# Column attention: first pair's normalisation and projections moved into the gated product before it, second pair's projections into the first sequence, row sums' widening moved by one group

**Profile.** One profiled execution on the slowest core, in us unless ns is written; L12 is line 12 of the kernel. 1 busy time (PEld: TensorE's weight loads), 2 busy tenths in 40 slices (PEclk: granted clock), 3 DMA queues, 4 the chain that ended last, 5 costly groups with the idle time before them and its releaser, 6 DMA issues. The chain is left out here.

```text
span 1752.4 us, 43496 instructions
## 1 busy us (share of the span) xinstructions
PE 1676.7 (96%) x15560; PEld 1090.1 (62%) x15560; DVE 1342.6 (77%) x2369; ACT 1305.6 (75%) x4472; POOL 1121.3 (64%) x1012
## 2 busy tenths in 40 slices
PE   8998899999989999999899999899999989999999
PEld 5664677775657777554444444577776557777655
DVE  5556898984778988456789887889885678898654
ACT  5445788887358888745799998788887538888863
POOL 5556999992579999703322221899995378999730
PEclk9999999999999999999899999999999999999999
DMA  3001111103011110201665553111102102110111
GB/s 91 2 2 43 27 31 26 26 20 88 13 37 26 32 26 20 56 15 35 124 102 100 104 94 59 48 26 32 26 20 56 52 12 44 26 32 20 44 31 42
DMA packets 67309, 74.90 MB, mean 43 GB/s; under 512 B 13380, under 2 KB 50968, under 8 KB 65048
## 3 DMA queue, kind: packets, MB, share of 16 engines
q1 hardware_dynamic: 67096, 72.13, 19.3%
HBM read 28.08 MB, written 10.49 MB: 22 GB/s over the span
## 5 line engine op out<-in xcount | busy, mean ns | idle before, releaser
L536 POOL TENSOR_TENSOR rsum<-pa,pb 128x512 f32<-128x512 f32 x256 | 325.6, 1292 | 63.8 <-DVE pa L452 42.3
L908 ACT ACTIVATE ffn_prob<-sc,ffn_nmax 128x128 f32<-128x128 f32 x928 | 326.7, 387 | 4.1 <-DVE ffn_nmax L824 4.1
L993 POOL TENSOR_TENSOR ffn_prob<-ffn_prob,ffn_rden 128x512 f32<-128x512 f32 x256 | 265.2, 1057 | 52.0 <-DVE ffn_rden L839 44.5
L545 POOL TENSOR_TENSOR rsum<-rsum,ffn_rnt 128x512 f32<-128x512 f32 x256 | 261.4, 1042 | 8.0 <-ACT ffn_rnt L930 5.7
L462 DVE TENSOR_TENSOR pb<-proj,tab 128x512 f32<-128x512 f32 x236 | 161.9, 686 | 85.8 <-ACT rn L506 85.4
L908 ACT ACTIVATION_READ_ACCUMULATOR ffn_prob<-sc,ffn_nmax 128x1 f32 x928 | 210.3, 227 | 0.0
L442 PE MATMUL pt<-ident,rsum 128*128 128x128 f32 x960 | 154.2, 284 | 10.4 <-POOL rsum L545 7.7
L442 PEld LDWEIGHTS pt<-ident,rsum 128*128 128x128 f32 x960 | 100.7, 141 | 91.8 <-ACT ffn_ptb L916 70.5
L824 DVE TENSOR_REDUCE ffn_nmax<-sc 128x4 f32<-128x512 f32 x232 | 148.6, 682 | 11.8 <-PE sc L723 8.5
L473 DVE TENSOR_REDUCE ffn_ss<-rn 128x16 f32<-128x1024 f32 x128 | 154.7, 1209 | 0.0
L452 DVE TENSOR_TENSOR pa<-proj,tab 128x512 f32<-128x512 f32 x236 | 150.9, 681 | 0.0
(11 more groups left out here) (322 smaller groups left out, 4348.7 us busy)
## 6 DMA issues: line engine op xcount, KB each, us to landing
ffn_v<-ffn_v SPq DMA_DIRECT2D x128, 128.0 KB, 2.3
column_ks<-qk_parts SPq DMA_DIRECT2D x64, 128.0 KB, 4.0
rn<-Y SPq DMA_DIRECT2D x32, 128.0 KB, 2.3
qk_parts<-column_hi SPq DMA_DIRECT2D x64, 64.0 KB, 1.6
qk_parts<-column_lo SPq DMA_DIRECT2D x64, 64.0 KB, 1.6
column_qs<-qk_parts SPq DMA_DIRECT2D x32, 128.0 KB
column_qs<-qk_parts SPq DMA_DIRECT2D x64, 64.0 KB
rn<-Y SPq DMA_DIRECT2D x32, 127.5 KB, 2.4
```

What stands on the lines that cost most here:

```text
L536: pool.tensor_tensor(K.sm[:, r, w], K.m1[:, r, w], K.m2[:, r, w], ALU.add).then_inc(S.f_sum, 1)
L545: pool.tensor_tensor(heads(K.sm[:, r, w]), heads(K.sm[:, r, w]), K.rnt[:, r, w * HEADS:(w + 1) * HEADS].unsqueeze(2).broadcast_to([P, HEAD ...
L908: ins = act.activation(K.prob[:, r, e, k], score_banks(i)[e][:, tokens(k)], ACT.Exp, bias=K.nmax[:, r, e, k:k + 1], accum_out=K.den[:, r, ...
L993: pool.tensor_tensor(K.prob[:, r, e], K.prob[:, r, e], K.rden[:, r, e].unsqueeze(2).broadcast_to([P, 4, P]), ALU.mult).then_inc(S.f_pn, 1)
```

**Timings so far.**

- time, median of 3 runs: 1757.11 us (1752.05 to 1757.42)
- the profiled execution: 1754.2 us, span 1752.4 us
- PE busy: 1676.7 us, 96% of the span
- DVE busy: 1342.6 us, 77%
- ACT busy: 1305.6 us, 75%
- POOL busy: 1121.3 us, 64%
- granted TensorE clock, mean: 0.993 of full speed
- column attention's block: from about 812.8 us

**Computes.**

```python
def attn_b(x, Wq, bq, Wk, bk, Wv, bv, Wo, bo):        # the column attention
    HEADS, H, dh = 16, 128, 8
    N, L, _ = x.shape                                  # 16 sequences of 256 tokens
    Q, K, V = (x @ Wq + bq, x @ Wk + bk, x @ Wv + bv)
    Q, K, V = (t.reshape(N, HEADS, L, dh) for t in (Q, K, V))
    scale = np.float32(1.0 / np.sqrt(H))
    scores = jnp.einsum('neax,nebx->neab', Q * scale, K * scale)
    A = jax.nn.softmax(scores, axis=2)
    Out = jnp.einsum('neab,neax->neax', A, V)
    return Out.reshape(N, L, H) @ Wo + bo

def ffn_layer(x, wqkv, qs, ksc, wo, lg, lb, w1, b1, w2, b2):   # DEPTH = 2 of them
    ...                                                # local attention, 8 heads of 64, window 64
    x = x + o @ wo
    h = layernorm(shift_token(x)) * lg + lb
    a, g = jnp.split(h @ w1 + b1, 2, axis=-1)          # 341 hidden columns each
    return x + (a * gelu(g)) @ w2 + b2

x = x + attn_a(layernorm(x), ...)                      # linear attention
x = x + ffn(layernorm(x), ...)
x = x + attn_b(layernorm(x), ...)
x = x + ffn(layernorm(x), ...)                         # same weights as the first ffn
```

**Modification.** Into the gated product of the second layer go, for the first pair: the inverse root (with a table load before and one after it), the normal, its high and low parts, the three projections, their evacuation, the split of queries and keys, and the writes of both sequences to DRAM. The first pair's centre keeps its bank and the other pairs' banks are rotated by two. In the attention's block the loads of sequences 0 and 1 are issued at once, each behind the memset of its half of the key tile; the normalisation starts at pair 1 with nothing of the first pair between; the second pair's three projections and their evacuations stand in groups 0 to 2 of sequence 0; the first scores wait for two pairs fewer. The widening of the row sums moves from the end of group 1 to group 2, behind the first inverses.

```diff
--- before.py
+++ after.py
@@ -1044,6 +1044,8 @@
                 load_shifted(sp, K, n + 1, q)
         if feeds:
             load_column_weights(sp, K)
+            for q in range(2):
+                write_column_sequence(sp, K, q, first_high(K), first_low(K))
         if final:
             rows = K.out.rearrange("b (u p) c -> p (b u) c", p=P)
             for p in range(PAIRS):
@@ -1056,6 +1058,10 @@
             for p in range(PAIRS):
                 pool.wait_ge(S.f_y, PAIRS * n + p + 1)
                 pool.tensor_tensor(K.X[:, pair(p)], K.X[:, pair(p)], K.Y[:, pair(p)], ALU.add).then_inc(S.f_xy, 1)
+        if feeds:
+            first_weights(pool, K)
+            first_token_low(pool, K)
+            first_parts(pool, K)
         if (n + 1) % DEPTH:
             split_query_key_weights(pool, K, n + 1)
             low_parts(pool, K, n + 1, 0)
@@ -1150,6 +1156,12 @@
                 column_centre(pe, K, 0)
             if feeds and x == 8:
                 column_variance(pe, K, 0)
+            if feeds and x == 12:
+                first_product(pe, K, 0)
+            if feeds and x == 13:
+                first_product(pe, K, 1)
+            if feeds and x == 14:
+                first_product(pe, K, 2)
             if final and x >= 5 and x % 3 == 2:
                 turn_output((x - 5) // 3)
         down(UPS - 1)
@@ -1178,6 +1190,10 @@
                 gelu(x)
             if feeds and x == 7:
                 column_square(act, K, 0)
+            if feeds and x == 9:
+                act.preload_act_table_set("natural_log_exp_and_others")
+                column_inverse_root(act, K, 0)
+                act.preload_act_table_set("gelu_and_others")
             if final and x >= 6 and x % 3 == 0:
                 keep_rows((x - 6) // 3)
             if (n + 1) % DEPTH:
@@ -1188,9 +1204,6 @@
                     keep_values(act, K, n + 1, x - 11, K.ss)
                 if r == 2 and 2 <= s < LEAD + 1:
                     keep_queries(act, K, n + 1, s - 2, K.ss)
-        if feeds:
-            act.preload_act_table_set("natural_log_exp_and_others")
-            column_inverse_root(act, K, 0)
         if final:
             keep_rows(PAIRS - 1)
 
@@ -1237,12 +1250,17 @@
                 residual(p - 1)
             if m == 1 and 1 <= p and p + 1 < PAIRS:
                 gate_split(dve, K, n, p + 1)
+            if feeds and x == 9:
+                first_scales(dve, K)
+            if feeds and x == 10:
+                column_normal(dve, K, 0)
+                first_token_high(dve, K)
+            if feeds and 13 <= x <= 15:
+                first_keep(dve, K, x - 13)
             if (n + 1) % DEPTH:
                 early(x)
         if (n + 1) % DEPTH:
             early(UPS)
-        if feeds:
-            column_normal(dve, K, 0)
         residual(PAIRS - 1)
 
     return sync, tensor, vector, scalar, gpsimd
@@ -1661,7 +1679,11 @@
 
 ENTRY = 2 * PAIRS
 
-column_cent = lambda K, p: (K.pt[0], K.pt[1], K.sc[0], K.sc[1])[p % 4]
+column_cent = lambda K, p: (K.pt[0], K.pt[1], K.sc[0], K.sc[1])[(p + 2) % 4 if p else 0]
+first_bank = lambda K, j: (K.pt[1], K.pt[0], K.ss)[j]
+first_full = lambda K: K.pa[:, 0]
+first_high = lambda K: K.pa[:, 1].bitcast(F32R)
+first_low = lambda K: K.hs.bitcast(F32R)
 column_var = lambda K, p: (K.ss, K.ob)[p % 2]
 
 
@@ -1670,6 +1692,83 @@
     S, d = K.s, K.d
     sp.dma_start(K.cw, d["c_column"]).then_inc(S.b_in, 16)
     sp.dma_start(K.spread, d["c_spread"]).then_inc(S.b_in, 16)
+
+
+def write_column_sequence(sp, K, q, high, low):
+
+    S = K.s
+    g, s = q // 2, q % 2
+    for j in range(2):
+        for k, (half, made) in enumerate(((high, S.b_hi), (low, S.b_lo))):
+            sp.wait_ge(made, 2 * g + j + 1)
+            for r in range(2):
+                u = 2 * s + r
+                sp.dma_start(K.scr[q, r, 2 * j + k].rearrange("x g t -> (x g) t"),
+                             half[:, j, u * B_RUN:(u + 1) * B_RUN].bitcast(F32)).then_inc(S.b_out[g % 2][s], 16)
+
+
+def first_weights(pool, K):
+
+    S = K.s
+    w = K.cw[:, 0:3 * P].rearrange("p (k c) -> p k c", c=P)
+    pool.wait_ge(S.b_in, 32)
+    pool.tensor_copy(K.fw_hi, w).then_inc(S.b_fhi, 1)
+    pool.wait_ge(S.b_fhi, 1)
+    pool.tensor_tensor(K.fw_lo, w, K.fw_hi.bitcast(F32), ALU.subtract).then_inc(S.b_flo, 1)
+
+
+def first_token_low(pool, K):
+
+    S = K.s
+    pool.wait_ge(S.ln_hi, PAIRS + 1)
+    pool.tensor_tensor(K.hlo[:, 0], K.lnf[:, 0], K.hhi[:, 0].bitcast(F32), ALU.subtract).then_inc(S.ln_lo, 1)
+
+
+def first_parts(pool, K):
+
+    S = K.s
+    for j in range(2):
+        pool.wait_ge(S.b_full, j + 1)
+        pool.tensor_copy(first_high(K)[:, j], first_full(K)[:, j]).then_inc(S.b_hi, 1)
+        pool.wait_ge(S.b_hi, j + 1)
+        pool.tensor_tensor(first_low(K)[:, j], first_full(K)[:, j], first_high(K)[:, j].bitcast(F32), ALU.subtract).then_inc(S.b_lo, 1)
+
+
+def first_scales(dve, K):
+
+    S = K.s
+    dve.wait_ge(S.b_in, 32)
+    dve.tensor_scalar(K.bs[:], K.cw[:, 4 * P:4 * P + 2], B_SCALE, None, ALU.mult).then_inc(S.b_bs, 1)
+
+
+def first_token_high(dve, K):
+
+    S = K.s
+    dve.wait_ge(S.ln_nrm, ENTRY + 1)
+    dve.tensor_copy(K.hhi[:, 0], K.lnf[:, 0]).then_inc(S.ln_hi, 1)
+
+
+def first_keep(dve, K, j):
+
+    S = K.s
+    dve.wait_ge(S.b_proj, j + 1)
+    if j == 2:
+        dve.wait_ge(S.f_xy, 1)
+        dve.tensor_scalar(K.Y[:, 0:PAIR], first_bank(K, 2)[:], K.cw[:, 4 * P + 2:4 * P + 3], None, ALU.add).then_inc(S.b_full, 1)
+        return
+    dve.wait_ge(S.b_bs, 1)
+    dve.tensor_scalar(first_full(K)[:, j], first_bank(K, j)[:], B_SCALE, K.bs[:, j:j + 1], ALU.mult, ALU.add).then_inc(S.b_full, 1)
+
+
+def first_product(pe, K, j):
+
+    S = K.s
+    if j == 0:
+        pe.wait_ge(S.b_flo, 1)
+        pe.wait_ge(S.ln_lo, PAIRS + 1)
+    pe.matmul(first_bank(K, j)[:], K.fw_hi[:, j], K.hhi[:, 0], start=True, stop=False)
+    pe.matmul(first_bank(K, j)[:], K.fw_hi[:, j], K.hlo[:, 0], start=False, stop=False)
+    pe.matmul(first_bank(K, j)[:], K.fw_lo[:, j], K.hhi[:, 0], start=False, stop=True).then_inc(S.b_proj, 1)
 
 
 def split_column_weights(pool, K, B):
@@ -1750,26 +1849,19 @@
     row_banks = (K.ss, K.pt[1])
     written, loaded_k, loaded_q = S.b_out, (S.b_kd0, S.b_kd1), (S.b_qd0, S.b_qd1)
 
-    bank = lambda g, j: K.proj[(3 * g + j) % 2] if 3 * g + j < 5 else K.ob
+    bank = lambda g, j: K.ob
 
     with nc.Block() as block:
         @block.sync
         def _(sp):
             def write_sequence(q):
-                g, s = q // 2, q % 2
-                for j in range(2):
-                    for k, (half, made) in enumerate(((B.hi, S.b_hi), (B.lo, S.b_lo))):
-                        sp.wait_ge(made, 2 * g + j + 1)
-                        for r in range(2):
-                            u = 2 * s + r
-                            sp.dma_start(B.scr[q, r, 2 * j + k].rearrange("x g t -> (x g) t"),
-                                         half[:, j, u * B_RUN:(u + 1) * B_RUN].bitcast(F32)).then_inc(written[g % 2][s], 16)
+                write_column_sequence(sp, K, q, B.hi, B.lo)
 
             def load(q):
                 g, s = q // 2, q % 2
                 sp.wait_ge(written[g % 2][s], B_WRITES * (g // 2 + 1))
                 if q < 2:
-                    sp.wait_ge(S.b_zero, 1)
+                    sp.wait_ge(S.b_zero, q + 1)
                 if q >= 2:
                     sp.wait_ge(S.b_sc, 16 * (q - 2) + 16)
                 for tile, done, pieces in ((B.ks, loaded_k[s], ((0, 2, 4), (2, 2, 4))), (B.qs, loaded_q[s], ((0, 0, 2), (2, 1, 2), (3, 0, 1)))):
@@ -1777,13 +1869,9 @@
                         for at, c0, c1 in pieces:
                             rows = slice(r * B_STEP + at * B_DH, r * B_STEP + (at + c1 - c0) * B_DH)
                             sp.dma_start(tile[rows, s].bitcast(F32),
-                                         B.scr[q, r, c0:c1].rearrange("c x g t -> (c x) g t")).then_inc(done, 16)
-
-            write_sequence(0)
+                                         K.scr[q, r, c0:c1].rearrange("c x g t -> (c x) g t")).then_inc(done, 16)
+
             load(0)
-            sp.wait_ge(loaded_k[0], B_LOADS_K)
-            sp.wait_ge(loaded_q[0], B_LOADS_Q)
-            write_sequence(1)
             load(1)
             write_sequence(2)
             write_sequence(3)
@@ -1814,16 +1902,18 @@
                 pool.tensor_copy(B.kh[:, s].rearrange("p a (g t) -> p a g t", t=B_T),
                                  B.ks[:, s].rearrange("p g (a t) -> p a g t", t=B_T)).then_inc(S.b_kh, 1)
 
+            for s in range(2):
+                pool.memset(B.ks[:, s].bitcast(F32), 0.0).then_inc(S.b_zero, 1)
             split_column_weights(pool, K, B)
-            pool.memset(B.ks[:].bitcast(F32), 0.0).then_inc(S.b_zero, 1)
             pool.memset(B.rd[:], 0.0).then_inc(S.b_zero, 1)
-            for p in range(1, PAIRS - 2):
+            for p in range(1, PAIRS - 4):
                 column_low(pool, K, p)
             reorder(0)
```

(80 more changed lines are left out.)

**Predicted.** TensorE was taken to limit the gated product, ACT's late-starting exponentials the attention. Gains of 8.9 + 4 + 1 less 3.4 us gave 10.5 us, counted down from 1757.11 to 1746.5 us, range 1740 to 1754.

**After the run.** The edit hardly moved the run time (-0.25%).

The changed kernel took 1750.28 us (median of 20 runs), the kernel before 1754.44 us (20 runs). The ratio is 0.9975, with a 95% interval of 0.9968 to 0.9982: 4.2 us faster, or 0.25%. The forecast of 1746.5 us lay 3.8 us too low, within 0.3% of the time before, an outcome to which the forecast had given 0.13. The forecast was counted down from 1757.11 us, the median of three runs; the 20 runs put the kernel before 2.7 us lower, so the forecast time lies nearer to the measured one than its gain of 10.5 us does.

The account below looks back on a forecast made before the run.

Parts of the forecast that it names:

- The widening: Attention block: the new place of the row sums' widening may give 1 us.
- the most likely case: Whole kernel: a gain of 10.5 us, to 1746.5 us; faster was given 0.82.
- The gated product: Second layer's gated product: 3.4 us of added work; the attention block starts at 811.5 instead of 812.8.
- the stall behind the two table loads: Gated product: two 1.28 us table loads and two ACT passes delay one gelu, perhaps 1 us of stall.
- nine matmuls: Gated product, TensorE saturated: nine added matmuls at 0.27 us cost 2.4 us.
- From the block's start to the first exponential: Attention's start: queries land near 826, inverse roots end near 827, first exponential near 827.5; 8.9 us gained.
- The second sequence's early load: Attention, 850 to 866 us: ACT idle for 4.5 us, of which 4 counted as gained by loading early.
- The case that ended slower: Shared DMA engines keep queries late, gated product stalls several times: about 1763 us; slower was given 0.05.

**Why the direction was right and the size was not.**

The change made the kernel 4.2 us faster, 0.25%, with an interval of 0.18% to 0.32%. The time lay inside the forecast range, but the most likely case, a gain of 10.5 us, was more than twice too large. Part of the nearness is luck: the forecast was counted from 1757.11 us, and 20 runs put the kernel before at 1754.44 us. Counted over the stretch that the change touches the gain was 5.34 us, so 5.2 us of the forecast did not come; the widening, which gave 1.1 us more than forecast, hides as much of what the other terms missed.

The main cause of the gain is twofold. The attention's exponentials start 4.1 us sooner after the block's start, 3.4 us of it by the change: 0.7 us came from a granted clock of 0.69 in the first 5 us of the block in the profiled execution before, where a kernel with the same code was granted 1.00 and took 22.87 us for 23.58. And the exponentials run for 4.0 us less in all, half of it by the widening alone (2.07 us). The gated product gives 2.8 us back, so the early start of the first pair is worth 1.3 us net against that execution (4.14 - 2.84), and 0.6 us with the clock's part taken out. The first pair's move was not run by itself.

**The gated product: forecast +2.1 us, measured +2.84.** I had put 3.4 us for the work moved in, less 1.3 us because the inverse root no longer delays the block's start. The second part was right: the distance from the last gelu to the block shrank by 1.23 us. The last gelu came 4.07 us later, and the mis-sized term is the stall behind the two table loads: I put 1 us, and with both loads taken out the stretch was 1.95 us shorter. The other 2.12 us are near the 2.4 us that I had put for nine matmuls. Both loads took 1.28 us each and the passes after each started 1.30 us behind the load's start. The Trainium skill ("ScalarE: Activation LUTs", What ACT_TABLE_LOAD costs) measures about 1283 ns for a load plus 1380 ns of draining, 2.66 us a switch. The trace agrees on the load, but shows no such drain here, and its 1.30 us decides.

**From the block's start to the first exponential: forecast 16.0 us, measured 19.44 (before 23.58).** This is the largest part that was missing, 3.4 us. The first inverse root came 3.75 us into the block (3.8 forecast), and the first scores at 15.1 us, near the 14.5 us at which I had put the queries. Both matches are partly luck: with TensorE's old order the root came at 3.11 us, and the scores did not wait for the queries but for TensorE's last variance, behind ACT's chain.

What failed is the step from there to the exponential. I reckoned that ACT's chain would keep its 1.73 us per pair and that the exponentials would follow it at once. Two things broke it. TensorE now computed the centres (the inputs less their mean) one pair further ahead on the same four banks, so every second root came 2.41 us after the one before. And DVE's casts of 0.43 us were stretched to 1.0 and 2.17 us beside GpSimd's passes, while the first maximum stood behind all of them in DVE's program. With TensorE's old order of centres back, the first exponential came 1.34 us sooner; with GpSimd's 1.89 us cast of the first sequence's keys cut into four parts, 0.86 us sooner; with both, 2.63 us sooner, which is 16.81 us after the block's start, and a time of 1747.16 us against 1754.77 us for the kernel before (ratio 0.9958, interval 0.9942 to 0.9974). So these two are the shown cause of 2.6 of the 3.4 us. The other 0.8 us is what I had left out of the sum: in that run the last pair's normal, cast and maximum took 2.4 us behind ACT's chain, where I had allowed 0.5 us, and the chain ended 1.1 us earlier than forecast.

The casts fit a rule of the Trainium skill ("SBUF — State Buffer", Who interferes with whom): a DVE copy or cast in one of its two-port modes and a GpSimd instruction exclude one another for the whole instruction. The trace agrees: 0.43 us alone, and when started inside a GpSimd pass the cast ended just after it, as at 833.66, behind a pass that ran from 833.11 to 834.38. DVE's normals, which read one operand from PSUM, stayed at 0.68 to 0.69 us in both cases. Which mode the casts ran in the trace does not show.

**The second sequence's early load: forecast 4 us, measured about 2.** The exponentials' stretch shrank by 4.03 us, of which the widening alone gave 2.07 on the kernel before. The other 1.96 us came with the rest of the change. Before, the second load was issued 28.1 us into the block, behind sequence 1's writes, and TensorE waited 2.2 us for its queries at 852.09; that wait is gone. Held back to 15.8 us into the block, until sequence 0's first scores were through, the second load cost nothing, so loading it at once is not what matters.

I had counted nearly all of ACT's idle time from 850 to 866 us as won and nothing as newly lost. But waits for maxima stayed, 2.18 us for one of them at 848.75, while TensorE had three more products in sequence 0 and was granted the lower clock level from 835.2 to 848.8 us. The clock's part shows in six kernels with the same three products: the earlier the full clock came back after the first exponential (6.8 to 10.4 us), the shorter this wait (1.03 to 2.18 us) and the whole stretch (243.65 to 245.00 us). The same eight row sums took 1.88 us at the lower level and 1.03 us at the full one. So 1.35 us of what is missing goes with the clock; the products' own part was not measured.

**The widening: forecast 1 us, measured 2.07.** Alone, on the kernel before, it gave 1752.39 us against 1755.59 us (ratio 0.9987, interval 0.9977 to 0.9997). Two passes on DVE stood ahead of a reciprocal for which TensorE's row sums waited, in every sequence. Behind it they cost little, and ACT's waits for maxima fell from 3.9 to 1.6 us over 187 us of steady work.

**The case that ended slower** supposed that the two loads, sharing the DMA engines, would bring the queries as late as before, and that the gated product would stall several times. The sharing is real: with the second load held back the DMA engines had finished the first one by 12 us after the block's start, and with both issued at once, in a kernel whose TensorE waited for the queries, the scores could start only at 15.36 us. It cost the changed kernel nothing, because its scores stood behind TensorE's last variance anyway and came at 15.14 and 14.99 us either way. In the kernel with both limits taken away TensorE did wait 1.80 us for the queries, until 14.82 us; whether holding the second load back would gain there was not run. The table loads stalled the gated product once, by 1.95 us.

**What to carry to other kernels.**

When a wait for a load is taken away, follow the next engine's program in order, not only its data: here scores were ready 4.3 us before the first exponential, because DVE's program had other work ahead of the first maximum. Look at what another engine does in the same microseconds as a short cast, and at how many banks a deeper lookahead really has. A start time that does not move shows only that something else stands there too: the two loads disturbed one another by some 3 us without moving the first scores. In a saturated steady state, put small passes behind whatever releases the engine that others wait for: moving two DVE passes by one place gave 2.07 us, more than the first pair's move gave net (0.6 to 1.3 us).

**What the runs showed of the hardware.**

- A DVE cast of 128x512 from fp32 to fp32r took 0.43 us alone, 1.00 us when it began inside a 1.27 us GpSimd pass, and 2.17 us when it began together with a 1.89 us GpSimd cast. Both times it ended 0.28 us after GpSimd's instruction (834.66 after 834.38, 833.03 after 832.75).
- The same code granted 0.91 of the clock from 158 to 198 us in one execution and 1.00 in another moved everything behind it by 3.0 us, most of what the whole change gave. Stretches at full clock repeated to 0.05 us (60.26 to 60.29 us in the gated product in five of the runs). A stretch with a part at the lower level did not: first to last exponential took 245.00 and 244.51 us with the same code, the clock being back at 1.00 10.3 and 8.5 us after the first exponential. The whole times of one kernel spread over 5 us (after) and 9 us (before).
- Two loads of one sequence each, issued one behind the other, finished the first one later: TensorE waited for its queries until 12.9 and 13.5 us after the first issue, and with the second load held back the DMA engines were idle 10.1 us after it.
